# First expert of a mixture of experts: products begin with three of five token tiles

**Trace summary.** How to read it: one execution, slowest core, us unless ns; L and a number is a source line. 1 busy time by engine, 2 the same in 40 slices (tenths; PEclk the granted TensorE clock), 3 DMA queues, 4 the chain that set the end, 5 groups by cost and what they waited for, 6 DMA issues and landing times. The chain is left out here.

```text
span 2213.5 us, 41671 instructions
## 1 busy us (share of the span) xinstructions
PE 2026.8 (92%) x17396; PEld 1201.7 (54%) x17396; DVE 1546.6 (70%) x2483; ACT 1092.5 (49%) x1076; POOL 727.7 (33%) x506
## 2 busy tenths in 40 slices
PE   6899999999996899999999999999991799999997
PEld 3554444444442344544444444444440699999997
DVE  7889999999994766756867778778557544444441
ACT  5778988989891232212444545444441323323231
POOL 3410000000001111333787888877540222222211
PEclk9999999999998999976999999999995799999999
DMA  7421212212114112444004113010213544444431
GB/s 270 150 81 53 79 47 76 70 52 77 51 57 150 70 57 66 144 143 91 25 21 91 39 38 78 20 39 15 77 57 115 198 105 109 123 124 124 124 62 24
DMA packets 92392, 187.69 MB, mean 85 GB/s; under 512 B 14924, under 2 KB 24140, under 8 KB 87820
## 3 DMA queue, kind: packets, MB, share of 16 engines
q1 hardware_dynamic: 83244, 164.04, 22.7%
q0 software_dynamic: 8960, 20.98, 5.2%
HBM read 139.25 MB, written 41.28 MB: 82 GB/s over the span
## 5 line engine op out<-in xcount | busy, mean ns | idle before, releaser
L1749 DVE TENSOR_REDUCE t_rm<-t_m 128x1 f32<-128x512 f32 (+3 forms) x640 | 372.6, 605 | 141.4 <-PE t_m L1890 88.9
L1674 ACT ACTIVATE t_E<-t_s 128x1024 f32<-128x1024 f32 (+3 forms) x320 | 277.3, 895 | 365.5 <-PE t_s L1907 198.7
L615 ACT ACTIVATE m_step<-m_ub,gat_bias 128x2048 bf16<-128x2048 f32 x128 | 250.0, 1989 | 14.1 <-DMA m_ub<-scratch_uac 8.6
L757 PE MATMUL m_bd<-m_mask,m_S 128*32 128x512 bf16 x3072 | 230.3, 379 | 10.9 <-DVE m_mask L705 10.9
L757 PE MATMUL m_bd<-gat_adjT,m_S 128*32 128x512 bf16 x2496 | 201.4, 379 | 4.8 <-PE m_dn L757 4.8
L2095 POOL DMA_INDIRECT out<-e_ye,e_token x40 | 80.6, 2016 | 338.9 <-DVE e_ye L2207 334.2
L942 POOL MEMSET k_triq<- 128x128 bf16 x1 | 0.2, 206 | 575.0 <-POOLq L2329 575.0
L757 PE MATMUL m_bd<-m_mask,m_neg 128*32 128x512 bf16 x2496 | 188.9, 379 | 0.0
L2268 PE MATMUL e_h<-e_xTh,e_w1h 128*128 128x320 f32 x512 | 159.0, 310 | 1.4 <-DVE e_xTl L2188 1.4
L2268 PE MATMUL e_h<-e_xTl,e_w1h 128*128 128x320 f32 x512 | 158.8, 310 | 0.0
L2268 PE MATMUL e_h<-e_xTh,e_w1l 128*128 128x320 f32 x512 | 158.7, 310 | 0.0
(11 more groups left out here) (374 smaller groups left out, 4399.0 us busy)
## 6 DMA issues: line engine op xcount, KB each, us to landing
a_adj<-in_adj SPq DMA_DIRECT2D x16, 1024.0 KB, 4.9
m_ub<-scratch_uac SPq DMA_DIRECT2D x16, 1024.0 KB, 4.9
e_w1r<-in_L_ffn_w SPq DMA_DIRECT2D x8, 2048.0 KB, 8.3
e_w2r<-in_L_ffn_w SPq DMA_DIRECT2D x8, 2048.0 KB, 9.0
tq_Q<-scratch_parts SPq DMA_DIRECT2D x36, 256.0 KB, 4.7
gat_scale<-scratch_uac SPq DMA_DIRECT2D x32, 256.0 KB
scratch_parts<-o_hi SPq DMA_DIRECT2D x32, 256.0 KB, 2.2
scratch_parts<-o_lo SPq DMA_DIRECT2D x32, 256.0 KB, 2.7
```

What stands on the lines that cost most here:

```text
L615: act.activation(step(n), ub[h % 2][:, :].rearrange("p (t q) -> p t q", t=T), ACT.Relu, bias=bias[:, j, h:h + 1], scale=BIG).then_inc(step ...
L757: return pe.matmul(out[c * TILE:(c + 1) * TILE, :], lhs, rhs[:, c * BANK:(c + 1) * BANK], **flags)
L1674: act.activation(E[n % 3][:, two, off:BANK], ps_s[:, two, off:BANK], ACT.Exp, scale=SCALE).then_inc(exp_done[z], 1)
L1749: dve.tensor_reduce(rm[:, h, t, ch:ch + 1], ps_m[i % 2][:, 0:w], AX, ALU.max).then_inc(entry_read, 1)
```

**Old kernel.**

- median of 3 runs: 2218.39 us
- the three runs: 2210.79 to 2219.24 us
- profiled execution: its own time: 2215.34 us
- profiled execution: its span in the profile: 2213.5 us
- mean granted TensorE clock: 0.954
- TensorE busy (matmul): 2026.8 us (92%)
- VectorE busy: 1546.6 us (70%)
- ScalarE busy: 1092.5 us (49%)

**Computes.**

```python
xe = xf[tok]                                            # 8 x 640 x 512, g2 is applied ahead
h = jax.nn.relu(jnp.einsum('ecd,edf->ecf', xe, w1))      # 8 x 640 x 1024
ye = jnp.einsum('ecf,efd->ecd', h, w2) * gates[..., None]
y = jnp.zeros_like(xf).at[tok.reshape(-1)].add(ye.reshape(-1, d))
```

**Change tried.** Before the first `hidden`, ScalarE and VectorE now split all four pieces of w1 first and then three token tiles. `hidden(0)` begins when three tiles are ready; the fourth tile is turned after product 1 and the fifth after product 3, and product 8 waits for all five. In addition TensorE runs 12 extra products of 512 columns in bfloat16 behind the two lists, and three more after each of the first three turns; they write a PSUM bank that is not in use yet, and nobody reads them. The other experts keep their order.

```diff
--- before.py
+++ after.py
@@ -2053,6 +2053,7 @@
         y_sent = [sem(f"e_ys{i}") for i in range(2)]
         PARTS = ((0, 0), (0, 1), (1, 0))
         HN = 2 * FK
+        LATER = {1: 3, 3: 4}
         BEHIND = {0: (0, 1), 1: (2,), 2: (3,), 3: (4,), 4: ()}
 
         w1c = lambda a, n: a[:, n, :]
@@ -2139,6 +2140,12 @@
                                    ps_t[s % 2][:, :].rearrange("p (k q) -> p k q", q=P), ACT.Copy).then_inc(x_high, 1)
 
                 def inputs(e):
+                    if e == 0:
+                        for s in range(4):
+                            split_plan(act, 1, e, s, True)
+                        for s in range(ST - len(LATER)):
+                            tokens(e, s)
+                        return
                     for s in range(ST):
                         if s < 4:
                             split_plan(act, 1, e, s, True)
@@ -2151,6 +2158,8 @@
                         act.wait_ge(h_full, e * HN + n + 1)
                         half, f = divmod(n, FK)
                         act.activation(hT[0][:, f, half * HC:(half + 1) * HC], ps_h[n % 4][:, 0:HC], ACT.Relu).then_inc(h_high, 1)
+                        if e == 0 and n in LATER:
+                            tokens(0, LATER[n])
 
                 for e in range(EXPERTS):
                     inputs(e)
@@ -2212,9 +2223,9 @@
                 mark(0)
                 take_list(0)
                 mark(1)
-                for s in range(ST):
-                    if s < 4:
-                        split_plan(dve, 1, 0, s, False)
+                for s in range(4):
+                    split_plan(dve, 1, 0, s, False)
+                for s in range(ST - len(LATER)):
                     tokens(0, s)
                 take_list(1)
                 for e in range(EXPERTS):
@@ -2253,8 +2264,10 @@
                 def hidden(e):
                     for n in range(HN):
                         half, f = divmod(n, FK)
+                        if n == FK and e == 0:
+                            pe.wait_ge(x_ready, ST)
                         if n == 0:
-                            pe.wait_ge(x_ready, e * ST + ST)
+                            pe.wait_ge(x_ready, e * ST + (ST if e else ST - len(LATER)))
                             pe.wait_ge(w1_ready, e * 4 + 4)
                         if n == 3:
                             pe.wait_ge(list_ready, min(e + 2, EXPERTS))
@@ -2270,6 +2283,8 @@
                                                start=(m == 0), stop=(m == 3 * KD - 1))
                                 m += 1
                         mm.then_inc(h_full, 1)
+                        if e == 0 and n in LATER:
+                            turn(0, LATER[n])
 
                 def outputs(e):
                     pe.wait_ge(w2_ready, e * 4 + 4)
@@ -2296,8 +2311,16 @@
 
                 make_list(0)
                 make_list(1)
+
+                def filler(count):
+                    for i in range(count):
+                        pe.matmul(ps_y[0][:, :], spot[:, 0, :], spot[:, 0:4, :].rearrange("p t q -> p (t q)"), start=True, stop=True)
+
+                filler(12)
                 for s in range(ST):
-                    turn(0, s)
+                    if s not in LATER.values():
+                        turn(0, s)
+                        filler(3)
                 for e in range(EXPERTS):
                     hidden(e)
                     outputs(e)
```

**Effect.** Change in run time: -0.26%.

| | before | changed |
|---|---|---|
| median of 17 runs | 2215.49 us | 2209.72 us |
| lowest and highest | 2209.32 to 2220.83 us | 2202.72 to 2216.09 us |
| span of the profiled execution | 2213.5 us | 2207.3 us |

The ratio of the times is 0.9974 with a 95% interval of [0.9963, 0.9985]: the changed kernel is faster by 5.8 us, with an interval of about 3 to 8 us. These are the page's lines of the changed kernel that answer to those shown of before; the one digit that moves for TensorE's clock is in slice 32, where the experts begin (7 before, 8 now).

The account below looks back on a forecast made before the run. From the first expert's first inner product, TensorE alone was taken to bound the kernel, so an earlier start would reach the end undiminished. 4.5 + 1.5 - 1.1 = 4.9 us off 2218.39 gave 2213.5 us, range 2205 to 2220.

Parts of the forecast that it names:

- the clock: First 7 us of the first expert's products: TensorE's clock rises earlier, among the twelve extra products, saving 1.5 us.
- the earlier start: First expert's first inner product, at 1738.07 us before: starts once the third tile is ready, about 1733.6, 4.5 us earlier.
- the two turns: Turns left over from the start enter TensorE's busy stretch of products and cost 2 times 0.55, or 1.1 us.
- the gap: TensorE's 5.40 us idle before the rows land, to be filled by 12 extra products estimated at 5.5 us.
- The way to no gain: Clock stays at half: start moves only about 1.8 us, two turns cost 2.2, making 2219 us; 3% chance of slower.
- the next expert's earlier weight load: Load of the next expert's weights moves up by some 6 us, but nothing waits for it then.

**Why the prediction held, and which of its steps were off.**

**What carries the gain.** The first expert's products start earlier because VectorE and ScalarE split all four weight pieces while the rows are still being gathered, and no longer between the tiles. Times here are counted from the mark, VectorE's first comparison for the list of the first expert, ahead of which nothing was changed. The measure is the last of ScalarE's 16 copies of the first expert's inner products. It stood 53.92 us behind the mark before the change and 48.66 us with it, 5.26 us less. With the pieces put back between the tiles, and all the rest of the change kept, it stood at 53.42 us: of 5.26 us, 0.50 were left. 3.25 of the 4.76 us lost are a later start of the products (22.58 us against 19.33 behind the mark), and 1.51 are the clock, which fell to half again after TensorE had idled for 3.87 us.

**What the other two parts give on top.** With five tiles ahead of the products rather than three, the last copy stood at 50.03 us, so the later tiles are worth 1.37 us, or 2.12 counted from the first turn, as the first rows landed 0.75 us earlier in that run. The extra products are worth 2.44 us on top of the new order (51.10 us without them). On the old order the extra products gave 1.02 us, or 2.03 counted from the first turn, since there the splitting bounds the start and not TensorE. The three losses add up to more than 5.26 us, so the parts need each other and their shares cannot be added.

**The sum.** Forecast were 4.5 us by the earlier start, 1.5 us by the clock and 1.1 us against it for the two turns that move among the products: 4.9 us. The two traces give 4.76, 1.37 and 0.87, together 5.26 us, and 17 runs of each kernel 5.77 us (0.9974, interval [0.9963, 0.9985], about 3 to 8 us). The gain at the start was put 0.26 us too low, the cost of the turns 0.23 us too high and the clock 0.13 us too high, which makes the 0.36 us by which the sum was low. The forecast 2213.5 us started from 2218.39, the median of three runs; over 17 runs the kernel before took 2215.49 and the changed one 2209.72. So 2.9 of the 3.8 us between forecast and measurement are the starting point.

**The start, 4.5 against 4.76.** The step that was off: the third tile was to be turned at about 1731.6 us, 17.6 behind the mark, because it shares a bank with the first tile and had to wait for that tile's low part, and the low parts were to follow the fourth weight piece without a gap. In the trace the third turn stands 17.30 us behind the mark, its weight load waits for the DMA of its rows until 17.26, and VectorE waits 0.41 us for ScalarE's copy ahead of the second and third low parts. The four pieces together took 4.87 us and ended at 1729.68, about when the first copy did (1729.58). The binding chain is thus the landing of the third tile, tied with the extra products behind the first two turns, then turn, copy and low part; VectorE's queue, from which the forecast was worked out, is just off it. Without the extra products the turns ran at half clock, and the third one did wait 0.40 us for the first tile's low part.

**The clock, 1.5 against 1.37.** The 1.37 us are what the extra products alone, on the old order, took off the stretch from the first product to the last copy (28.46 us against 29.83). The forecast said that the clock would rise among the twelve products in the gap. It did, but only with the last of them: their weight loads stand 0.43 us apart up to 1726.42 us, and the window from 1726.8 on is granted 1.00. Each was estimated at 0.46 us and took 0.43, and the last ran at the full clock, so they left 0.87 us of the gap. Over this rest ahead of the first turn and the 0.76 us ahead of the first product the clock stayed at 1.00. The forecast said nothing of a fall after longer idle time, and the run with the weights split in turn with the tiles showed one. The Trainium skill, in "TensorE: Matmul & The Clock Gate", section "Part 1: The HAM clock gate (the "warmup" mystery)", has it that "the default state is throttled, and activity releases the throttle". The granted 0.50 up to 1726.8 us, from the idle stretch into the last of the twelve products, and 1.00 from there on agree. The same page of the Trainium skill, in its section "HAM oscillation — how this bites in real kernels", says that a wait for data between bursts of products brings the throttle back, so that the next burst starts at the low clock. The trace agrees on the fall, with 0.54 after the gap of 3.87 us, but not on its place: the first products behind the gap still ran at 1.00, for over 1 us.

**The two turns, 1.1 against 0.87.** Half of a turn's shown length of 1.09 us was taken for each. Between the products a turn adds 0.44 us (2.20 between two copies against 1.76): a turn shown from 1736.18 to 1736.78 had the next product start at 1736.54, so the end of the shown length overlaps with it.

**The way to no gain.** The forecast's strongest adverse case had the clock stay at half and the three extra products behind each turn hold the next one for 1.4 us. The clock did not stay at half: turns two and three ran at 1.00. There the three extra products took 0.65 us, and a turn with them 1.10 us, which is also the distance at which the rows landed, so they cost the next turn no more than 0.04 us. They had no room left, though: with five tiles ahead, where the fourth and fifth turn stood 1.14 us apart, they held the fifth for 0.21 us after its weight load had begun. The forecast that nothing would wait for the next expert's earlier weight load also held on the critical path: the load was issued 6.2 us earlier against the mark (at 16.48 us instead of 22.66). ScalarE waited 0.97 us for the present expert's second weights, and the first copy still stood 2.06 us behind the first product, as in the run with the old order and extra products.

**Not tried.** Whether the nine extra products behind the turns are needed beside the twelve was not run; neither was another number than twelve, though the clock rose only with the last of them. The weights ahead by themselves, with five tiles first and no extra products, were not run either, so what that order gives alone is not shown.

**What to carry to other kernels.**

Where a stage starts on data that are still in flight, put everything that needs only other data ahead of the first arrival on the in-order engines: here the split weight pieces standing between the tiles cost 3.25 us of start and 1.51 us of clock. Extra products on an idle TensorE pay only if the work behind them is fed soon enough: they gave 2.44 us with the new order and 1.02 us with the old one, and behind a gap of 3.87 us ahead of the products the clock was lost again. They must also end before the data arrive: behind the turns here, three of them just did. A gain of 5 us in 2210 is read from a common point inside the trace, since the code ahead of it alone moved by 8 us between executions.

**What the runs showed of the hardware.**

The clock fell not in the gap but behind it: with the weights in turn it was granted 1.00 while TensorE idled for 3.87 us, the products ran at full pace for about 1.2 to 1.5 us, and then at half pace (0.54 from 1739 to 1742 us) before it was 1.00 again from 1742 on. TensorE at 2.4 GHz took 0.44 us for three products of 320 columns (a quarter of the pace of 1.76 us for twelve), and at 1.2 GHz 0.80 us. The rows of the tiles were gathered while two weight matrices were loading: turns that waited for their rows followed each other by 1.10 us in the changed kernel and by 1.19 to 1.53 us with five tiles first, and the first turn began anywhere between 14.3 and 16.0 us behind the mark in six executions. The windows of that stretch in the changed kernel show a DMA share of 1.00 to 1.05 at 347 to 394 GB/s.
